# Residual sums, gate logits, spread weights and shared expert's down products moved between TensorE's slots and PSUM banks

## The diff under test

The change edits TensorE's order between the end of attention and the up products of expert 3, the banks that four results go to, and the order on ScalarE and VectorE that goes with it.

- The fillers at six sites go: five at `xn2_0` (its number in the table is now 0), two at `xn2_1`, one at `gl`, two each at `glt0` and `glt1`, three at `weighed`. The calls at `ug1` and `wfull`, whose numbers were 0, go too.
- The residual sums of rows B move: half 0 to just behind `h2_done` 2, half 1 in two pieces of two images behind each half's gate logits. Of the residual sums of rows A, half 1, three images instead of two stand ahead of the second `turn_h`.
- The gate logits go to banks 3 and 4 (before 7 and 4), the turned routing weights to bank 6 (before 7), the spread weights to banks 3 and 5 (before 2 and 7).
- Since bank 6 holds the turned weights, the gate product of expert 2, half 1, stands behind them and behind `w_flat_done` 2 now; TensorE waits for `gated1` 2 ahead of the turning and for `silu0` 3 and `silu1` 3 ahead of the spreading.
- The shared expert's down products for both halves stand in one run with the two spreads between them.
- The wait for `weighed` 2 moves to just ahead of the up products of expert 3.
- On ScalarE `gate_act(2, 1, 0)` stands ahead of the copies of the turned weights. On VectorE `split_up(3, 1)` stands ahead of expert 2's gates, and `down_lo(2, 0)` and both `weigh(2, ...)` ahead of the two `hidden_lo(2, ...)`.

```diff
@@ -62,7 +62,7 @@
...
-    "ap0": 0, "ap1": 0, "ac": 5, "ao": 3, "xn2_0": 5, "xn2_1": 2, "gl": 1, "glt0": 2, "glt1": 2, "ug1": 0, "wfull": 0, "scores_late": 5, "gather": 1, "selected": 1, "weighed": 3}
+    "ap0": 0, "ap1": 0, "ac": 5, "ao": 3, "xn2_0": 0, "xn2_1": 2, "gl": 1, "glt0": 2, "glt1": 2, "ug1": 0, "wfull": 0, "scores_late": 5, "gather": 1, "selected": 1, "weighed": 3}
 
 
 def layout(parts):
@@ -935,25 +935,25 @@
                     mm(out[:, TOK * i:TOK * i + TOK], h2[:, b, FA * part:FA * part + FA],
                        c("ident", TOK)[:, 0:TOK], start=(i == 0), stop=False, skip_group_check=True)
 
+            pe.wait_ge(s["h2_done"], 2)
+            residual_sums(sumB[0], 1, range(0, 4))
             keep_busy("xn2_0", bank[7])
             pe.wait_ge(s["h2_done"], 4)
             residual_sums(sumA[0], 0, range(0, 4))
             pe.wait_ge(s["xn2_done"], 1)
             turn_h(xn2, 0, bank[3], bank[4], "h2T_ps")
-            residual_sums(sumA[1], 0, range(4, 6))
-            keep_busy("xn2_1", bank[7])
+            residual_sums(sumA[1], 0, range(4, 7))
             pe.wait_ge(s["xn2_done"], 2)
             turn_h(xn2, 1, bank[5], bank[6], "h2T_ps")
-            residual_sums(sumA[1], 0, range(6, 8))
+            residual_sums(sumA[1], 0, range(7, 8))
 
             pe.wait_ge(s["small_split"], 2)
-            keep_busy("gl", bank[7])
             for hf in range(2):
                 pe.wait_ge(s["t_hi"], 2 * (hf + 7))
                 pe.wait_ge(s["t_lo"], 2 * (hf + 7))
-                w_still(bank[7 - 3 * hf][0:EXPERTS, 0:H2N], gate_w, 0, EXPERTS, EXPERTS,
+                w_still(bank[3 + hf][0:EXPERTS, 0:H2N], gate_w, 0, EXPERTS, EXPERTS,
                         slice(H2N * hf, H2N * hf + H2N)).then_inc(s["gl_ps"], 1)
-                keep_busy(f"glt{hf}", bank[3])
+                residual_sums(sumB[1], 1, range(4 + 2 * hf, 6 + 2 * hf))
             pe.wait_ge(s["gl_done"], 2)
             for b in range(BLOCKS):
                 last = tr(bank[5][:, EXPERTS * b:EXPERTS * b + EXPERTS], glT[:, BLK * b:BLK * b + BLK],
@@ -976,7 +976,7 @@
             def spread(hf):
 
                 pe.wait_ge(s["wT_lo"], hf + 1)
-                mm(sumB[hf], sel_w[:, :], wT[:, H2N * hf:H2N * hf + H2N], start=True, stop=True)\
+                mm(bank[3 + 2 * hf][:, 0:H2N], sel_w[:, :], wT[:, H2N * hf:H2N * hf + H2N], start=True, stop=True)\
                     .then_inc(s["wb_ps"], 1)
 
             kw = {"start": False, "stop": False, "skip_group_check": True}
@@ -1035,40 +1035,39 @@
             pe.wait_ge(s["gd_done"], 1)
             up_gate(0, 1, 0)
             weights_ready(1)
-            keep_busy("ug1", bank[7])
             up_gate(1, 0, 1)
             up_gate(1, 1, 1)
             weights_ready(2)
             up_gate(2, 0, 0)
             up_or_gate(2, 1, 0, 0)
 
-            keep_busy("wfull", bank[7])
             pe.wait_ge(s["wfull_done"], 2)
+            pe.wait_ge(s["gated1"], 2)
             for i in range(BLOCKS // 2):
-                last = tr(bank[7][0:48, BLK * i:BLK * i + BLK], wfull[:, i, :], c("ident"))
+                last = tr(bank[6][0:48, BLK * i:BLK * i + BLK], wfull[:, i, :], c("ident"))
             last.then_inc(s["wT_ps"], 1)
-            up_or_gate(2, 1, 0, 1)
             hidden_ready(0)
             down_a(0, 0, 0)
             down_a(0, 1, 0)
             pe.wait_ge(s["sel_done"], 1)
+            pe.wait_ge(s["silu0"], 3)
             spread(0)
+            down_b(0, 0, 0)
+            down_b(0, 1, 0)
+            pe.wait_ge(s["silu1"], 3)
+            spread(1)
+            down_low(0, 0, 0)
+            down_low(0, 1, 0).then_inc(s["down_done"], 1)
             pe.wait_ge(s["w_flat_done"], 2)
-            spread(1)
+            up_or_gate(2, 1, 0, 1)
             pe.wait_ge(s["small_split"], 3)
             for part in range(2):
                 for n in (1, 0):
                     mm(sumA[part], bd_w[:, n, 0:FA], wT[:, H2N * part:H2N * part + H2N], **kw)
-            keep_busy("weighed", bank[3])
-            pe.wait_ge(s["weighed"], 2)
-            for part in range(2):
-                residual_sums(sumB[part], 1, range(HALF_IMG * part, HALF_IMG * part + HALF_IMG))
-                down_b(0, part, 0)
                 for n in (1, 0):
                     mm(sumB[part][0:FB, :], bd_w[:, n, FA:DIM], wT[:, H2N * part:H2N * part + H2N], **kw)
-            down_low(0, 0, 0)
-            down_low(0, 1, 0).then_inc(s["down_done"], 1)
             weights_ready(3)
+            pe.wait_ge(s["weighed"], 2)
             up_gate(3, 0, 1)
             up_gate(3, 1, 1)
             down(1, 1)
@@ -1257,7 +1256,7 @@
                 hi_of_turned(bank[3 + 2 * hf][:, 0:H2N], bank[4 + 2 * hf][0:FB, 0:H2N], H2N, tok, "h2T_ps", hf + 1)
             for hf in range(2):
                 act.wait_ge(s["gl_ps"], hf + 1)
-                a(glT[:, H2N * hf:H2N * hf + H2N], bank[7 - 3 * hf][0:EXPERTS, 0:H2N], ACT.Identity,
+                a(glT[:, H2N * hf:H2N * hf + H2N], bank[3 + hf][0:EXPERTS, 0:H2N], ACT.Identity,
                   bias=col("gate_b", EXPERTS)).then_inc(s["gl_done"], 1)
             act.wait_ge(s["gd_done"], 1)
             a(gexp[:, :, :], gexp[:, :, :], ACT.Exp).then_inc(s["ge_done"], 1)
@@ -1316,15 +1315,15 @@
             gate_act(1, 1, 1)
             down_hi(1, 1)
             gate_act(2, 0, 0)
+            gate_act(2, 1, 0)
             act.wait_ge(s["zeros_done"], 11)
             act.wait_ge(s["wT_ps"], 1)
             for hf in range(2):
-                a(wT[0:EXPERTS, H2N * hf:H2N * hf + H2N], bank[7][32 * hf:32 * hf + EXPERTS, 0:H2N], ACT.Copy)\
+                a(wT[0:EXPERTS, H2N * hf:H2N * hf + H2N], bank[6][32 * hf:32 * hf + EXPERTS, 0:H2N], ACT.Copy)\
                     .then_inc(s["wT_hi"], 1)
-            a(w_flat[:, H2N:T2], bank[7][32:32 + EXPERTS, 0:H2N], ACT.Copy).then_inc(s["w_flat_done"], 1)
+            a(w_flat[:, H2N:T2], bank[6][32:32 + EXPERTS, 0:H2N], ACT.Copy).then_inc(s["w_flat_done"], 1)
             act.wait_ge(s["wT_lo"], 1)
-            a(w_flat[:, 0:H2N], bank[7][0:EXPERTS, 0:H2N], ACT.Copy).then_inc(s["w_flat_done"], 1)
-            gate_act(2, 1, 0)
+            a(w_flat[:, 0:H2N], bank[6][0:EXPERTS, 0:H2N], ACT.Copy).then_inc(s["w_flat_done"], 1)
             split_up(3, 1)
             hid_hi(1, 0, 1)
             hid_hi(1, 1, 1)
@@ -1728,7 +1727,7 @@
                 dve.wait_ge(s[f"gated{hf}"], n + 1)
                 if isinstance(n, int) and n == 1:
                     dve.wait_ge(s["wb_ps"], hf + 1)
-                    weights = bank[(2, 7)[hf]][:, 0:H2N]
+                    weights = bank[3 + 2 * hf][:, 0:H2N]
                 else:
                     if hf == 0:
                         dve.wait_ge(d_w_all[p], 8 * (n - p))
@@ -1825,22 +1824,22 @@
             hidden_lo(0, 1, 0)
             down_lo(1, 1)
             dve.wait_ge(s["wT_hi"], 1)
-            v.tensor_tensor(wT[32:32 + EXPERTS, 0:H2N], bank[7][0:EXPERTS, 0:H2N], f(wT[0:EXPERTS, 0:H2N]),
+            v.tensor_tensor(wT[32:32 + EXPERTS, 0:H2N], bank[6][0:EXPERTS, 0:H2N], f(wT[0:EXPERTS, 0:H2N]),
                             ALU.subtract).then_inc(s["wT_lo"], 1)
             dve.wait_ge(s["w_flat_done"], 1)
             v.tensor_tensor(wT[32:32 + EXPERTS, H2N:T2], w_flat[:, H2N:T2], f(wT[0:EXPERTS, H2N:T2]),
                             ALU.subtract).then_inc(s["wT_lo"], 1)
             weigh(1, 0, 1)
             weigh(1, 1, 1)
+            split_up(3, 1)
             gate(2, 0, 0)
             gate(2, 1, 0)
-            split_up(3, 1)
             hidden_lo(1, 0, 1)
             hidden_lo(1, 1, 1)
+            down_lo(2, 0)
             weigh(2, 0, 0)
-            down_lo(2, 0)
+            weigh(2, 1, 0)
             hidden_lo(2, 0, 0)
-            weigh(2, 1, 0)
             hidden_lo(2, 1, 0)
             with dve.Fori(0, 6) as it:
                 expert(2 * it + 3, 1)
```

## The program it belongs to

```python
h = _L0_tok_ref(x, ...)                    # patches, ff, windowed attention, ff
h = concatenate([h, txt], axis=1)          # 8 x 96 x 192
h = h + _L0_attn_ref(_layernorm(h), ...)   # attention of 10 picked tokens per image, added back
h = h + _L0_ffn_ref(_layernorm(h), ...)    # mixture of experts

# _L0_ffn_ref, xt: 768 x 192, 16 experts in 8 groups of 2, hidden width 128
scores = softmax(xt @ gate_w + gate_b)
s = scores + bias
gmask = the 4 best groups by the sum of their 2 scores
idx = top 4 experts of s inside gmask
w_full = 2.5 * scores at idx, zero elsewhere          # 768 x 16
up = silu(xt @ Wu[e] + bu[e]);  gt = xt @ Wg[e] + bg[e]   # every expert, every token
y = sum_e (up * gt * w_full[:, e]) @ Wd[e] + w_full @ bd
sh = silu(xt @ sWu + sbu) * (xt @ sWg + sbg)          # the shared expert
y = y + sh @ sWd + sbd
```

## Where the time went without the edit

| | us |
|---|---|
| median of 3 runs | 237.15 (237.05 to 239.15) |
| profiled execution, device time | 238.68 |
| its span in the profile | 236.7 |
| outside the span | 1.98 |
| TensorE busy | 222.0 (94%) |
| VectorE busy | 159.6 (67%) |
| ScalarE busy | 110.9 (47%) |
| GpSimd busy | 36.3 (15%) |
| mean granted TensorE clock | 0.989 |

### Its profile

One profiled execution on the slowest core, in us unless ns is written; L12 is line 12 of the kernel. 1 busy time (PEld: TensorE's weight loads), 2 busy tenths in 40 slices (PEclk: granted clock), 3 DMA queues, 4 the chain that ended last, 5 costly groups with the idle time before them and its releaser, 6 DMA issues.

```text
span 236.7 us, 4330 instructions
## 1 busy us (share of the span) xinstructions
PE 222.0 (94%) x1470; PEld 192.9 (81%) x1470; DVE 159.6 (67%) x419; ACT 110.9 (47%) x220; POOL 36.3 (15%) x58
## 2 busy tenths in 40 slices
PE   7898988988999999999899999999999999999992
PEld 4677988865678988677587689899999999999991
DVE  0378996796731546454867679868787777878763
ACT  2057616165555355460203464546555565655542
POOL 6030059132501043303003000000000000000000
PEclk9999997999999999999999999999999999999998
DMA  6999000000000000003000000254544445454203
GB/s 188 338 407 257 16 1 3 0 3 1 0 0 3 0 0 3 0 1 91 0 3 0 0 0 20 82 191 138 178 128 131 144 152 152 153 155 133 85 0 100
DMA packets 10366, 19.27 MB, mean 81 GB/s; under 512 B 1456, under 2 KB 4800, under 8 KB 10352
## 3 DMA queue, kind: packets, MB, share of 16 engines
q1 hardware_dynamic: 10352, 19.09, 26.1%
HBM read 18.44 MB, written 0.64 MB: 81 GB/s over the span
## 4 chain that ended last, share of the span: by engine, by line
PE 69%; DVE 19%; ACT 4%; DMA 3%; issue 2%; POOL 1%; SPq 1%; DVEq 0%
PE bank L528 7%; PE bank L529 6%; PE bank L530 6%; PE bank L531 6%; PE bank L532 6%; PE bank L553 4%; DMA rows<-in_rows 3%; PE bank L671 2%; PE bank L988 2%; PE bank L994 2%; PE bank L998 2%; PE bank L989 2%; PE bank L990 2%; DVE act1s L1396 2%; PE bank L651 2%
## 5 line engine op out<-in xcount | busy, mean ns | idle before, releaser
L1291 ACT ACTIVATE hid_s<-hid 128x384 fp32r<-128x384 f32 x34 | 17.7, 524 | 24.2 <-DVE hid L1738 23.9
L553 PE MATMUL bank<-filler 128*128 128x512 bf16 x92 | 27.7, 400 | 1.3 <-POOL table L430 1.3
L1720 DVE SCALAR_TENSOR_TENSOR gated<-bank,expert_raw,silu 128x384 f32<-128x384 f32 x32 | 19.6, 615 | 7.7 <-PE bank L532 7.3
L1744 DVE TENSOR_TENSOR hid_s<-hid,hid_s 128x384 fp32r<-128x384 f32 x34 | 18.6, 553 | 9.1 <-ACT hid_s L1291 9.1
L1281 ACT ACTIVATE silu<-bank,expert_raw 128x384 f32<-128x384 f32 x34 | 19.6, 578 | 9.4 <-PE bank L532 9.3
L528 PE MATMUL bank<-tA,ug_w 128*128 128x384 f32 x68 | 23.2, 341 | 0.1
L531 PE MATMUL bank<-tB,ug_w 128*128 128x384 f32 x68 | 22.9, 337 | 0.0
L529 PE MATMUL bank<-tA,ug_w 128*128 128x384 f32 x68 | 22.9, 336 | 0.0
L530 PE MATMUL bank<-tA,ug_w 128*128 128x384 f32 x68 | 22.9, 336 | 0.0
L532 PE MATMUL bank<-tB,ug_w 128*128 128x384 f32 x68 | 22.9, 336 | 0.0
L1738 DVE TENSOR_TENSOR hid<-w_all,gated 128x384 f32<-128x384 f32 x30 | 16.6, 552 | 1.3 <-DMA w_all<-routing_weights 1.3
(11 more groups left out here) (303 smaller groups left out, 550.5 us busy)
## 6 DMA issues: line engine op xcount, KB each, us to landing
w_all<-routing_weights SPq DMA_DIRECT2D x15, 384.0 KB, 3.7
expert_raw<-in_experts SPq DMA_DIRECT2D x17, 256.0 KB, 3.7
expert_raw<-in_experts SPq DMA_DIRECT2D x17, 97.0 KB, 2.0
patches<-in_patches SPq DMA_DIRECT2D x3, 384.0 KB, 7.3
ff_raw<-in_ff SPq DMA_DIRECT2D x1, 768.0 KB, 7.4
kv_raw<-in_kv SPq DMA_DIRECT2D x1, 578.0 KB, 10.4
patch_w<-in_patch_w SPq DMA_DIRECT2D x2, 288.0 KB, 3.8
ff_raw<-in_ff SPq DMA_DIRECT2D x1, 576.0 KB, 7.5
```

The costliest lines, as they stand in the source:

```text
L553: mm(out[:, :], filler[:, 0:128], filler[:, :], start=True, stop=True)
L1291: a(hid_s[p][:, 0, H2N * hf:H2N * hf + H2N], hid[hf][:, :], ACT.Copy)\
L1720: v.scalar_tensor_tensor((hid if first else gated)[hf][:, :], bank[4 + 2 * hf][:, 0:H2N], expert_raw[:, p, BG:BG + 1], silu[hf][:, :], ALU ...
L1744: v.tensor_tensor(hid_s[p][:, 1, tok], hid[hf][:, :], f(hid_s[p][:, 0, tok]), ALU.subtract)\
```

## Forecast, written ahead of the run

TensorE's own work was taken to bound the kernel behind 154.7 us. Gains of 0.2 early and 1.95 before expert 3's up product sum to 2.15, rounded to 2.1: 237.15 - 2.1 = 235.0 us, range 234.4 to 236.0.

## Measured

Run time went down by 0.8%.

| | before | changed |
|---|---|---|
| median, us | 237.56 (20 runs, 236.94 to 239.40) | 236.37 (20 runs, 234.59 to 237.36) |
| ratio, 95% interval | | 0.992 (0.9895 to 0.9946) |
| profiled execution, us | 238.68 | 234.66 |
| its span, us | 236.7 | 232.7 |
| TensorE busy | 222.0 (94%) | 217.3 (93%) |

Ratios leave out executions more than 1.5% above the kernel's fastest one; medians and counts keep them.

A forecast was written before the change was run, and what follows sets the result against it.

The forecast's parts named there:

- The bound and the landmarks: Behind 154.7 us TensorE's own work bounds; starting expert 3's up product earlier moves the end by as much.
- The condition, that the pieces keep ahead: Behind expert 3's up product, VectorE, ScalarE and the transfers must stay ahead of TensorE for the gain to reach the end.
- From the turned weights to expert 3: Stretch from turning the routing weights to expert 3's up product: about 5.55 us in place of 7.50, 1.95 less.
- The new wait: Ahead of the shared expert's A products, TensorE waits 0.68 us for VectorE's low hidden pieces, plus 0.1 for the restart.
- The second spread: Spreading half 1's weights waits for its low piece at 149.57; with the restart 0.0 to 0.2, taken as 0.1 us.
- The early stretch: Second turning 0.16 us earlier, through copies and gate logits to turning the logits: gain 0.2 us, between 0.0 and 0.35.
- The transfer: Routing weights through DRAM for expert 2: start only 0.2 us earlier; new VectorE order leaves 0.7 slack, old order waits 0.4.
- the rival: Late routing-weights transfer cuts the gain at expert 2's down products; 235.4 us if the chain keeps 3.33 us; chance 14%.
- The cover of the early gap: Rows B's residual sums, half 0, replace five fillers behind `h2_done` 2: cost zero; 0.88 us if the cover were gone.
- The clock rivals: At short gaps the granted clock falls once, 236.6 us, chance 7%, or twice, 238.3 us, chance 4%.
- The median: Whole kernel's median forecast at 235.0 us, from 237.15 minus 2.1; the forecast keeps 48%.

The follow-up runs named there:

- run 5: Changed kernel with eight fillers at `qkv0` and VectorE's old order for expert 2: 110.53 us from line 924 to the end, device time 237.67 us.
- Run 6: Changed kernel with eight fillers at `qkv0`, expert 2's gate product (half 1) back behind the turning, banks rearranged: 235.07 us median, ratio 0.987 to the kernel before.
- run 10: Changed kernel without `qkv0` fillers, gate product back behind the turning, expert 2's down products waiting per half: 235.05 us median, ratio 0.986 to the kernel before.
- Run 3: Kernel before with eight fillers at `qkv0` and the six sites' fillers removed, sums not moved: 238.59 us median, ratio 1.0034 to the kernel before.
- run 4: Changed kernel with eight fillers at `qkv0`, rows B's residual sums moved behind the turned weights: 238.12 us median, ratio 0.9998 to the kernel before.
- runs 1 to 8: First eight follow-up experiments; the kernel before ran beside them in two sets of 23 executions, medians 237.40 and 237.45 us.
- run 1: Kernel before with eight fillers at `qkv0`, in the gap at 34 us: 237.13 us median of 12, ratio 0.9985 to the kernel before.

## Review

### Why the prediction was right, and where it wasn't

**The bound and the landmarks: right.** Whatever lets expert 3's up product start earlier moved the end by as much: 75.03 and 74.98 us behind expert 4 in the two kernels, 74.98 to 75.10 in all twelve profiles. The condition, that the pieces keep ahead, held in the changed kernel and not in runs 5, 6 and 10.

**From the turned weights to expert 3: right, size and reason.** 5.55 forecast, 5.55 measured. The new wait, 0.68 and 0.1 for the restart by forecast, is 0.71 from the turning's end to the product and 0.08 for the restart (146.10 to 146.35 in place of 0.17), and judged by the times its releaser is VectorE's low piece (146.00 against 146.10). Run 6 shows the wait as a cause: with the gate product in its place the stretch loses 0.85. The second spread, one of the two terms taken at 0.1, starts 0.05 late behind its two products and then takes 0.25 to the next in place of 0.17 (147.81 to 148.06).

**The early stretch: right in kind, 0.13 for 0.2.** The second turning came 0.18 earlier, forecast 0.16. But it is now a restart behind a wait: its second matmul starts 0.14 us behind the first, before it was 0.08. What is left, 0.12, goes through the copies to VectorE's low piece of half 1. Before:

```profile
132.27 0.24 PE L760 MATMUL bank<-const,xn 96*64 96x96 f32 x1
...
134.16 0.55 DVE L1356 TENSOR_TENSOR tB<-bank,tB 64x384 fp32r<-64x384 f32 x1
```

Changed:

```profile
130.17 0.25 PE L760 MATMUL bank<-const,xn 96*64 96x96 f32 x1
...
132.06 0.55 DVE L1355 TENSOR_TENSOR tB<-bank,tB 64x384 fp32r<-64x384 f32 x1
```

The second logits start 0.15 us behind the end of that piece before (134.71, 134.86) and now (132.61, 132.76), and 0.14 or 0.15 behind it in all twelve profiles. So it's this piece that releases them, though no idle time is shown: the view counts it from the modelled end of the matmul ahead. The forecast was 132.67 by TensorE's own order and 132.72 by the copies, and the copies decide. The turning of the logits came at 134.44, forecast 134.37. The first logits were late too, 131.34 for 131.25, since they also start 0.15 behind their piece, where I had 0.06; but the path doesn't go through them. Run 3, with the fillers gone and the sums not moved, has 11.25 us here: the gain is that of the fillers, and the moved sums cost nothing.

**The transfer: slack 0.59 for 0.7, but the rival was priced too low.** With VectorE's old order I gave the wait 0.4 us; run 5, a single execution, measured 1.03. The landing was 0.44 us later behind the turned weights than in before's profile (8.32 against 7.88), and I had left out the 0.10 from the piece's end to TensorE's start and 0.07 for the restart. Over the twelve profiles the landing varies from 7.83 to 8.32, and the slack has to be read against that spread, not against one execution. That this part gives nothing by itself wasn't run; before had 1.5 us of slack there. What it protects is a third to a half of the gain (0.7 to 1.03 of 2.02).

**The cover of the early gap: the cost right, its use not seen.** I wrote that the residual sums of rows B cost nothing in their new place, and so it is: the sums behind them start at 127.39, 1.98 ahead of 129.37. What I had no term for is what they do there. With the early gaps empty (runs 3 and 4) the mean clock was low in 21 of 24 executions, and in run 4's profile the fall stands right behind the 1.39 us gap and costs 2.1 us. So in that execution the price of an empty gap was over twice the 0.88 that I had given for the cover gone. From the earlier trace rows I had taken that gaps up to 1.04 us do no harm. That agrees with the gaps that the change leaves, up to 0.71 us; the gap that it would leave without the moved sums is 1.39.

**The clock rivals.** They didn't come in the profiled execution: 1.00 from 126 us to the loop's end, among idle times of 0.32, 0.20, 0.24 and 0.71. In all 20 executions, five had a mean clock of 0.990 or less, against 12 of the 46 of the kernel before beside runs 1 to 8; so the changed kernel falls about as often. Where those five fell isn't known. By the rule of "TensorE: Matmul & The Clock Gate" in the Trainium skill, section "A second HAM failure mode: psum-queue depth-cycling", on frequent short idle times that make the clock go back and forth, more short gaps should have cost clock here. The changed kernel's trace doesn't agree for gaps of up to 0.71 us; the single fall in run 4, behind a gap of 1.39 us, isn't the back and forth that the section tells of.

**The median: open in part.** From line 924 to the end the change is worth 2.02 us, close to the forecast; by medians it is 1.19. Eleven of the 20 executions of the changed kernel lie at 236.27 or above, nine at 235.69 or below. Five of the eleven have a mean clock of 0.987 or 0.988. The other six have 0.993 to 0.996, hardly under the 0.994 to 1.00 of the nine, so it isn't all clock. Line 924 starts anywhere from 123.13 to 125.34 us in the profiles, and they show two reasons. From the first product with `ff_w` (line 528) to line 924 it takes 105.33 to 105.39 us in the nine profiles without a fall of the clock there, and 106.86 to 106.92 in the three with one. And that first product, which stands behind the loading of the inputs, starts between 17.77 (run 4) and 19.80 us (run 10). It stands at 18.26 before and at 17.81 in the changed kernel:

```profile
18.26 0.36 PE L528 MATMUL bank<-tA,ff_w 128*128 128x256 f32 x1 [0.62 <-DVE tB L1356]
```

```profile
17.81 0.36 PE L528 MATMUL bank<-tA,ff_w 128*128 128x256 f32 x1 [0.59 <-DVE tB L1355]
```

A late start of up to 2.0 us has the size of what stretches the six. That it's what stretched them isn't shown, and why the start varies stays open.

### What to carry to other kernels

Measure a local change between two landmarks of the trace that enclose it, and from the last one to the end; here medians of 20 would have shown six tenths of it and the two spans twice of it. Ask of each filler what gap it would leave: real work that took the place of the fillers kept the clock as they had, and with the early gaps empty most executions fell. Which of these gaps needs the cover wasn't tried one by one, and the three fillers near 151 us went without a replacement. When a transfer sets the start of a chain, put everything else of that chain ahead of it and read the slack against the transfer's spread over executions; and when a wait appears, look for a product that needs none of the results waited for and give it a bank of its own.

### What the runs showed of the hardware

- A gap of 1.39 us was followed by a fall of the clock in one profile (run 4, 0.57 and 0.58 in two windows of four us) and not in another (run 3, 1.00); one of 1.82 us by 0.68 before and by 1.00 in the changed kernel. The length of the gap alone doesn't decide it.
- The clock can fall in a stretch without a long gap: runs 3 and 5 have 0.65 and 0.71 at 50 to 52 us and 0.50 at 52 to 54, run 1 has 1.00 in both with the same code. Ahead of it stand only 0.62 us of idle time and 48 products of 64 columns (run 3).
- All twelve profiles, before's too, show a lower clock once more in their last few microseconds, behind the expert loop (from 230 us on in the changed kernel's, from 234 us on in before's; 0.50 to 0.95 in windows of two us). So a mean clock a little under 1.00 doesn't by itself tell of a fall ahead of that.
- The round trip of the routing weights through DRAM takes 7.83 to 8.32 us from the turned weights to VectorE's start over the twelve profiles, 5.36 to 5.85 from the end of ScalarE's last copy. That copy ends 2.46 to 2.48 us behind the start of the turning in each, so the 0.5 us of difference lies in the transfer.
- Behind a wait the first down or up product of 384 columns is followed by the next start after 0.25 to 0.28 us, in place of 0.17 (146.10 to 146.35 and 134.92 to 135.20 in the changed kernel). The first gate logit, with 16 weight columns, shows no such delay (131.34 to 131.51).
